# First attention on eight cores: maxima in two slots, scores in three single banks, one accumulator bank

## The diff under test

Maxima after the first 14 get two slots of two banks of their own (banks 0 to 3). Scores, shifts and the first two turns share a ring of three single banks (6, 4, 5), with one list, S_RING, that gives the order; each exponential of 128x1024 becomes two of 128x512 while this ring is in use (steps 0 to 111). The last 16 steps take pairs of banks again. Units 0 to 13 are accumulated in bank 7, which is started anew at units 6 and 12. The maxima run 16 steps ahead instead of 14, two of them ahead of the steady loop. In a step TensorE does the value products, then the maxima, then the scores; before it was maxima, value products, scores. The shift is turned at tile 2 of a unit instead of 4 (the last at 2 instead of 3). The last pair but one is now turned by itself, and the last two units are turned with 256 columns each instead of 512. Three products are added to one of the stretches that keep TensorE busy near the start.

```diff
@@ -31,38 +31,61 @@
 PAIRS = H // 2
 UNITS = 2 * PAIRS
 STEPS = UNITS * TILES
-M_AHEAD = 14
 HELPED = 7
+HEAD = 2 * HELPED
+M_AHEAD = 16
+TAIL = STEPS - M_AHEAD
 SHIFT_0 = 11
 STACK_3_AFTER, COPY_LAST = 6, 3
 V_AFTER = {2: (0,), 4: (1,), 7: (2,), 8: (3,), 11: (4,), 12: (5,), 13: (6, 7)}
 WARM_UP, GN_WARM, LN_WARM = 8, 5, 6
 LN_BANK = 3
 
-STACK_WARM, START_WARM = (2, 5, 1, 5), 6
+STACK_WARM, START_WARM = (2, 8, 1, 5), 6
 STEP_WARM = 2
 E_RING = 9
 M_RING = 3
 SLOTS = 3
-RAW_AT, SHIFT_AT, O_TURN_AT, O_COPY_AT, INVERT_AT = 2, 4, 5, 6, 8
+RAW_AT, SHIFT_AT, O_TURN_AT, INVERT_AT = 2, 2, 5, 10
 
 V_LAG = 3
 LAST_UNIT = STEPS - TILES
-LAST_SHIFT_AT = 3
+LAST_SHIFT_AT = 2
 
 V_SLOT = [p % 3 if p < 6 else 0 for p in range(PAIRS)]
 V_ORDER = [p for s in range(3) for p in range(PAIRS) if V_SLOT[p] == s]
 SLOT_PAIRS = [sum(V_SLOT[p] == s for p in range(PAIRS)) for s in range(3)]
 SLOT_FIRST = [sum(SLOT_PAIRS[:s]) for s in range(3)]
 
-OUT_BANK = [6] * 6 + [7] * 6 + [6, 7, 6, 7]
-OUT_HALF = [u % 2 for u in range(12)] + [0, 0, 1, 1]
-OUT_START = (0, 6, 12, 13, 14, 15)
-SHIFT_BANK = [6] + [13 - OUT_BANK[u - 1] for u in range(1, UNITS)]
+OUT_BANK = [7] * 14 + [6, 7]
+OUT_HALF = [u % 2 for u in range(14)] + [0, 0]
+OUT_START = (0, 6, 12, 14, 15)
 SHIFT_COLS = 256
 
-TURNS = (5, 11, 14, 15)
-TURN_BANK_OF = (6, 7, 6, 7)
+TURNS = (5, 11, 13, 14, 15)
+O_TURN_2_AT, O_TURN_3_AT = STEPS - 11, STEPS - 3
+
+M_BANK, S_BANKS, TAIL_BANK = (0, 2), (6, 4, 5), (0, 2, 4)
+
+S_RING = []
+for _i in range(TAIL):
+    S_RING += [("s", _i, 0), ("s", _i, 1)]
+    _u, _kt = divmod(_i, TILES)
+    if _u + 2 < UNITS and _kt == SHIFT_AT:
+        S_RING.append(("shift", _u + 1, 0))
+    if _u - 1 in TURNS[0:2] and _kt in (O_TURN_AT, O_TURN_AT + 1):
+        S_RING.append(("turn", TURNS.index(_u - 1), _kt - O_TURN_AT))
+S_AT = {x: n for n, x in enumerate(S_RING)}
+
...
@@ -165,23 +185,37 @@
             ones = 2 if pair % 3 == 1 else 0
             return 16 * (ones + 4 * ((pair + 2) // 3))
 
-        def slot(item):
-            at = SLOT_BANK[item % SLOTS]
+        def m_slot(b):
+            at = SLOT_BANK[b % SLOTS] if b < HEAD else M_BANK[b % 2]
             return ps[:, at:at + 2, :]
 
-        def slot_free(pe, item):
-
-            before = item - SLOTS
-            if before < 0:
+        def m_free(pe, b):
+
+            if b >= HEAD + 2:
+                pe.wait_ge(z["m_read"], b - 2 - HEAD + 1)
+            elif b >= HEAD:
+                pe.wait_ge(z["m_helped"], (HEAD - 2, HEAD)[b - HEAD])
+            elif b >= SLOTS and (b - SLOTS) % 2 == 0:
+                pe.wait_ge(z["m_over"], b - SLOTS + 2)
+            elif b >= SLOTS:
+                pe.wait_ge(z["m_helped"], b - SLOTS + 1)
+
+        def ring_free(pe, kind, n, part=0):
+
+            at = S_AT[kind, n, part] - len(S_BANKS)
+            if at < 0:
+                if S_BANKS[at] == 6:
+                    pe.wait_ge(z["shiftT_sb"], 1)
+                else:
+                    pe.wait_ge(z["m_over"], HEAD)
                 return
-            if before < 2 * HELPED and before % 2 == 0:
-                pe.wait_ge(z["m_over"], before + 2)
-            elif before < 2 * HELPED:
-                pe.wait_ge(z["m_helped"], before + 1)
-            elif before in M_ITEM:
-                pe.wait_ge(z["m_read"], M_ITEM.index(before) - 2 * HELPED + 1)
+            kind, n, part = S_RING[at]
+            if kind == "s":
+                pe.wait_ge(z["e_done"], 2 * n + part + 1)
+            elif kind == "shift":
+                pe.wait_ge(z["shiftT_sb"], n + 1)
             else:
-                pe.wait_ge(z["e_done"], S_ITEM.index(before) + 1)
+                pe.wait_ge(z["o_read"], 2 * n + part + 1)
 
         @block.sync
         def _(sp):
...
@@ -300,8 +334,8 @@
             for u in range(UNITS):
                 if u + 2 < UNITS:
                     shift(u + 1)
-                if u - 1 in TURNS[0:2]:
-                    normalise(u - 1)
+                if u - 2 in TURNS[0:2]:
+                    normalise(u - 2)
                 for _ in range(PREPARE if u >= PREPARE_FROM else 0):
                     next(prepare, None)
 
...
 
             def shift_out(u):
                 act.wait_ge(z["shiftT_ps"], u + 1)
                 if u:
                     act.wait_ge(z["shift_ld"], 32 * u)
-                nc.scalar.copy(shiftT[:], ps[0:16, SHIFT_BANK[u], SHIFT_COLS:SHIFT_COLS + 64].bitcast(BF16)).then_inc(z["shiftT_sb"], 1)
+                nc.scalar.copy(shiftT[:], ps[0:16, shift_bank(u), SHIFT_COLS:SHIFT_COLS + 64].bitcast(BF16)).then_inc(z["shiftT_sb"], 1)
 
...
+                u, kt = divmod(i, TILES)
+                if u - 1 in TURNS[0:2] and kt == RAW_AT:
+                    raw(u - 1)
                 act.wait_ge(z["s_ready"], i + 1)
                 if i >= E_RING:
                     act.wait_ge(z["pv_done"], i - E_RING + 1)
-                nc.scalar.activation(e_ring[:, i % E_RING], slot(S_ITEM[i]), ACT.Exp).then_inc(z["e_done"], 1)
-                for step, u in extras.get(i, ()):
-                    step(u)
+                if i < TAIL:
+                    for a in range(2):
+                        nc.scalar.activation(e_ring[:, i % E_RING, a, :], ps[:, ring_bank("s", i, a), :], ACT.Exp).then_inc(z["e_done"], 1)
+                else:
+                    at = TAIL_BANK[(i - TAIL) % 3]
+                    nc.scalar.activation(e_ring[:, i % E_RING], ps[:, at:at + 2, :], ACT.Exp).then_inc(z["e_done"], 2)
+                if u + 2 < UNITS and kt == SHIFT_AT:
+                    shift_out(u + 1)
+                if u - 1 in TURNS[0:2] and kt in (O_TURN_AT, O_TURN_AT + 1):
+                    o_copy(u - 1, kt - O_TURN_AT)
 
             act.wait_ge(z["gn_norm"], 1)
             for n in range(NEAR):
...
+                v.tensor_copy(shiftT[:], ps[0:16, shift_bank(u), SHIFT_COLS:SHIFT_COLS + 64].bitcast(BF16)).then_inc(z["shiftT_sb"], 1)
 
             last_shift()
 
             def raw(u):
+                n, columns = TURNS.index(u), 512 if u == UNITS - 3 else 256
+                v.wait_ge(z["pv_done"], TILES * (u + 1))
+                v.wait_ge(z["oT_ps"], min(2 * n, n + 3))
+                v.tensor_copy(o_raw[:, 0:columns], ps[:, OUT_BANK[u], 0:columns]).then_inc(z["o_raw_done"], 1)
+
+            def normalise(u):
+
                 n = TURNS.index(u)
-                v.wait_ge(z["pv_done"], TILES * (u + 1))
-                v.wait_ge(z["oT_ps"], n)
-                v.tensor_copy(o_raw[:], ps[:, TURN_BANK_OF[n], :]).then_inc(z["o_raw_done"], 1)
-
-            def normalise(u):
-
-                n, qc = TURNS.index(u), u % 2
-                v.wait_ge(z["oT_ps"], n + 1)
-                v.wait_ge(z["o_all"], 6)
-                turned = ps[:, TURN_BANK_OF[n], :].rearrange("p (x c) -> p x c", c=32)
-                v.reciprocal(o_inv[:, :, 0:1], turned[:, :, DH:DH + 1]).then_inc(z["o_last"], 1)
-                v.wait_ge(z["o_last"], 3 * (n - 2) + 1)
-                for r in range(2):
-                    x = slice(8 * r, 8 * r + 8)
-                    v.tensor_tensor(o_all[:, 4 * qc:4 * qc + 4, 6 + r, :, :], turned[:, x, 0:DH].rearrange("p (t a) c -> p t a c", a=2),
-                                    o_inv[:, x, 0:1].rearrange("p (t a) c -> p t a c", a=2).broadcast_to([P, 4, 2, DH]), ALU.mult).then_inc(z["o_last"], 1)
-
-            for u in late:
-                invert(u)
+                pair, first, tiles = (6, 0, TILES) if u == UNITS - 3 else (7, 4 * (u % 2), 4)
+                v.wait_ge(z["oT_ps"], n + 4)
+                if n == 2:
+                    v.wait_ge(z["o_all"], 6)
+                turned = ps[:, OUT_BANK[u], 0:64 * tiles].rearrange("p (x c) -> p x c", c=32)
+                v.reciprocal(o_inv[:, 0:2 * tiles, 0:1], turned[:, :, DH:DH + 1]).then_inc(z["o_last"], 1)
+                v.wait_ge(z["o_last"], 2 * (n - 2) + 1)
+                v.tensor_tensor(o_all[:, first:first + tiles, pair, :, :], turned[:, :, 0:DH].rearrange("p (t a) c -> p t a c", a=2),
+                                o_inv[:, 0:2 * tiles, 0:1].rearrange("p (t a) c -> p t a c", a=2).broadcast_to([P, tiles, 2, DH]), ALU.mult).then_inc(z["o_last"], 1)
+
+            raw(UNITS - 3)
+            normalise(UNITS - 3)
             raw(UNITS - 2)
             normalise(UNITS - 2)
 
...
@@ -692,25 +725,32 @@
                 pair, qc = divmod(u, 2)
                 if kt == 0:
                     pe.wait_ge(z["shift_ld"], 32 * (u + 1))
-                item = S_ITEM[i]
-                slot_free(pe, item)
+                if i < TAIL:
+                    for a in range(2):
+                        ring_free(pe, "s", i, a)
+                elif i < TAIL + 2:
+                    pe.wait_ge(z["m_read"], STEPS - HEAD - 1 + i - TAIL)
+                else:
+                    pe.wait_ge(z["e_done"], 2 * max(i - 2, TAIL))
                 for a in range(2):
                     rows = slice(HALF_ARRAY * a, HALF_ARRAY * a + HEAD_ROWS + 2)
```

(113 more changed lines are left out.)

2 lines of the change are left out of this document (removed).

## What the kernel has to compute

```python
def _L0_attn_ref(x, Wq, bq, Wk, bk, Wv, bv, Wo, bo, lq1, lk1, lq2, lk2, gn_w, gn_b):
    b, s, d = x.shape            # 2, 1024, 128
    h, dh = lq1.shape            # 16, 8
    scale = dh ** (-0.5)
    q = (x @ Wq + bq).reshape(b, s, h, dh)
    k = (x @ Wk + bk).reshape(b, s, h, dh)
    v = (x @ Wv + bv).reshape(b, s, h, dh)
    lam = jnp.exp((lq1 * lk1).sum(-1)) - jnp.exp((lq2 * lk2).sum(-1)) + LAMBDA_INIT
    scores = jnp.einsum('bihd,bjhd->bhij', q, k) * scale * lam[None, :, None, None]
    attn = jax.nn.softmax(scores, axis=-1)
    out = jnp.einsum('bhij,bjhd->bihd', attn, v)
    mean = out.mean(axis=(1, 3), keepdims=True)
    var = out.var(axis=(1, 3), keepdims=True)
    normed = (out - mean) * jax.lax.rsqrt(var + EPS)
    normed = normed * gn_w[None, None, :, :] + gn_b[None, None, :, :]
    return normed.reshape(b, s, d) @ Wo + bo
...
x = L0_attn_x                    # [2, 1024, 128]
x = _layernorm(x + _L0_attn_ref(x, ...), axis=-1)
x = _layernorm(x + _L0_ffn_ref(x, ...), axis=-1)   # windowed attention, then 32 experts, 4 for each token
```

## Where the time went without the edit

| what | value |
|---|---|
| time, median of 3 runs | 296.72 us (293.92 to 297.77) |
| the profiled execution | 293.27 us, span 291.5 us |
| granted TensorE clock of the cores | 0.989 to 0.996 |
| PE busy | 273.9 us (94%) |
| VectorE (DVE) busy | 231.2 us (79%) |
| ScalarE (ACT) busy | 202.9 us (70%) |
| maxima on DVE, L526, 114 of 128x1024 | 135.3 us busy, mean 1219 ns, 7.3 us idle before them |
| exponentials on ACT, L422, 128 of 128x1024 | 129.7 us busy, mean 1027 ns, 23.5 us idle before them |

### Its profile

The page is one execution under the profiler, slowest core; times in us unless marked ns, Lnnn a source line. Parts: engine busy times, 40 slices in busy tenths (PEclk is TensorE's granted clock), DMA queues, the critical chain, the costliest instruction groups (busy, mean ns, idle before and its releaser), DMA issues.

```text
span 291.5 us, 6260 instructions; the slowest of 8 cores (287.6 to 291.5 us)
## 1 busy us (share of the span) xinstructions
PE 273.9 (94%) x2321; PEld 125.0 (43%) x2321; DVE 231.2 (79%) x467; ACT 202.9 (70%) x348; POOL 75.3 (26%) x128
## 2 busy tenths in 40 slices
PE   7999899999999989999999999988977999999992
PEld 2334222322222323223223232455546476899991
DVE  0758799999989889999998970358799854989772
ACT  2767688888888878888888899512488953865420
POOL 8040000000030082133200700015477631522100
PEclk9999999999999999999999999999979999999998
DMA  6463223442773000000000000003600000076400
GB/s 154 152 200 134 81 59 118 111 124 77 201 188 92 1 6 0 3 1 3 3 1 3 0 3 5 0 0 81 230 0 3 0 3 0 7 233 236 146 0 18
DMA packets 19945, 19.48 MB, mean 67 GB/s; under 512 B 2936, under 2 KB 16904, under 8 KB 19912
## 3 DMA queue, kind: packets, MB, share of 16 engines
q1 hardware_dynamic: 18796, 18.43, 21.3%
q10 hardware_dynamic: 1120, 0.66, 0.9%
HBM read 15.70 MB, written 3.31 MB: 65 GB/s over the span
## 4 chain that ended last, share of the span: by engine, by line
PE 72%; issue 9%; DVE 7%; DMA 4%; ACT 4%; POOL 3%; SPq 1%; POOLq 0%; DVEq 0%; ACTq 0%
PE ps L719 23%; PE ps L699 13%; PE ps L681 11%; PE ps_w L1275 3%; PE ps_w L1259 2%; PE ps L647 2%; PE ps L639 2%; PE ps_w L1241 2%; PE ps_e L1693 2%; DMA w_attn<-in_w_attn 1%; ACT probs L1058 1%; PE ps_w L1289 1%; DMA q_stack<-qk_rows 1%; PE ps_e L1676 1%; PE ps_e L1680 1%
## 5 line engine op out<-in xcount | busy, mean ns | idle before, releaser
L422 ACT ACTIVATE e_ring<-ps 128x1024 f32<-128x1024 f32 x128 | 129.7, 1027 | 23.5 <-PE ps L699 19.7
L526 DVE TENSOR_REDUCE neg_parts<-ps 128x2 f32<-128x1024 f32 x114 | 135.3, 1219 | 7.3 <-PE ps L681 4.9
L719 PE MATMUL ps<-e_ring,v_stage 128*32 128x256 f32 x1024 | 81.4, 391 | 0.0
L681 PE MATMUL ps<-k_stack,q_stack 48*128 48x512 bf16 x256 | 49.0, 383 | 1.8 <-DMA q_stack<-qk_rows 1.0
L699 PE MATMUL ps<-q_stack,k_stack 50*128 50x512 bf16 x256 | 49.5, 386 | 0.7 <-DMA q_stack<-shiftT 0.7
L699 PEld LDWEIGHTS ps<-q_stack,k_stack 50*128 50x128 bf16 x256 | 12.2, 92 | 52.1 <-issue 29.7
L719 PEld LDWEIGHTS ps<-e_ring,v_stage 128*32 128x32 f32 x1024 | 20.3, 108 | 31.2 <-issue 28.7
L281 POOL CAST shift<-neg_top 128x8 bf16<-128x8 f32 x15 | 2.8, 189 | 99.7 <-DVE neg_top L492 86.5
L681 PEld LDWEIGHTS ps<-k_stack,q_stack 48*128 48x128 bf16 x256 | 12.4, 93 | 24.4 <-ACT e_ring L422 13.0
L1527 ACT ACTIVATE silu<-ps_e 128x256 f32<-128x256 f32 x32 | 12.3, 385 | 14.6 <-PE ps_e L1680 14.5
L1058 ACT ACTIVATE probs<-probs,bias 128x256 f32<-128x256 f32 x32 | 15.9, 500 | 3.5 <-DVE bias L1133 3.4
(11 more groups left out here) (226 smaller groups left out, 373.4 us busy)
## 6 DMA issues: line engine op xcount, KB each, us to landing
w_raw<-in_L_ffn_W_up SPq DMA_DIRECT2D x6, 512.0 KB, 7.5
share_all<-share_rows SPq DMA_DIRECT2D x6, 512.0 KB, 4.8
w_down<-in_L_ffn_W_down SPq DMA_DIRECT2D x4, 512.0 KB, 5.8
qk_rows<-parts SPq DMA_DIRECT2D x4, 384.0 KB, 3.1
k_stack<-qk_rows SPq DMA_DIRECT2D x14, 96.0 KB
q_stack<-qk_rows SPq DMA_DIRECT2D x14, 96.0 KB
qk_rows<-parts SPq DMA_DIRECT2D x4, 256.0 KB, 3.3
parts<-in_L_ffn_W_up SPq DMA_DIRECT2D x4, 256.0 KB, 5.8
```

The source lines that it names most:

```text
L422: nc.scalar.activation(e_ring[:, i % E_RING], slot(S_ITEM[i]), ACT.Exp).then_inc(z["e_done"], 1)
L526: v.tensor_reduce(neg_parts[:].rearrange("p r t c a -> p (r t c) a")[:, at, :], slot(M_ITEM[b]), AX.X, ALU.max, negate=True).then_inc(z["m ...
L681: m = mm(slot(item)[:, a, :], q_stack[rows, pair, q0:q0 + P], k_stack[rows, pair, 512 * c:512 * c + 512], start=True, stop=not less)
L719: m = mm(ps[row:row + 32, bank, at:at + 256].rearrange("p (t q) -> p t q", t=2), v_stage[:, kt, 2 * V_ORDER.index(pair) + a, :], e, start= ...
```

## Measured

The kernel now needs 0.7% more time.

The changed kernel is a little slower: 296.16 us against 294.24 us (medians of 20 runs each), a ratio of 1.007 with a 95% interval of 1.0043 to 1.0097. The kernel before stands at 294.24 us here and not at the 296.72 us of its first three runs. Some executions run in a slower state, in which one die's cores show a lower clock; every ratio here compares executions outside that state.

The account below looks back on a forecast made before the run. The prediction took VectorE's maxima, 1.21 us a step, to set the pace through the first attention. Its terms, -3.8 + 1.9 - 0.8 + 0.3 = -2.4 us, gave 294.3 us, between 290.5 and 298.5.

Parts of the forecast that it names:

- VectorE was to end its last maximum 3.8 us earlier: First attention: 1.6 us of start waits plus about 2.2 us of other waits removed, so VectorE's last maximum ends 3.8 us earlier.
- VectorE sets the pace, so a better ring cannot shorten a quiet step.: First attention: VectorE's maxima run back to back at 1.21 us a step; TensorE can do a step in 1.11 us.
- 1.6 us of waits at the start go, since two maxima are done ahead.: Start of the steady loop: VectorE's waits of 0.62 and 0.98 us should go, with two maxima done before it.
- About 2.2 us of the other waits go.: Steady loop: about 2.2 of the other 5.7 us go, through the earlier shift and maxima not waiting for score-held slots.
- Two more steps at the end cost 1.9 us, the shorter turn gives 0.8 us back.: After the last maximum: 16 steps instead of 14, 0.94 us per exponential, cost 1.9 us; the smaller last turn saves 0.8 us.
- Three more warming products cost 0.3 us.: STACK_WARM: three extra products may be half hidden, costing an estimated 0.3 us.
- Halving the exponential costs little, and a pass round the ring takes some 1.05 us.: ScalarE: two half exponentials take 1.08 us, under the 1.21 us step; ring pass 0.55 + 0.39 us and two handoffs, some 1.05 us.
- The wait for the second half behind a shift: Three single banks: after a shift or a turn, scores wait for the exponential's second half too; no separate cost given.
- The way to the other side that was named: Handoffs, maxima ahead of scores, stretch steps to 1.27 us; 6.7 us lost over 112 steps, about 301 us; slower by over 2% 0.11.

## Looking back

### Why the prediction was wrong

The forecast was 294.3 us, 2.4 us faster than the 296.72 us known then; measured was a ratio of 1.007, about 2 us slower (296.16 us against 294.24 us). That 296.16 us lies inside the stated range of 290.5 to 298.5 us is luck: the median of the first three runs of the kernel before was 2.5 us above that of its 20. VectorE was to end its last maximum 3.8 us earlier; counted from its first 128x1024 reduction it ended it 1.6 us later.

**The main cause is the ring of three single banks.** The scores of a step may be written only when the first half of the exponential just before has been done (ScalarE has read the bank). The pass is 0.39 us of products, 0.595 us of half an exponential and 0.19 us of handoffs and weight load, 1.17 us in all, and TensorE's step is exactly that long, although TensorE can do a step in 1.11 us. Quiet steps did gain by it, as they took 1.21 us before. But shifts and turns go through the same ring. Behind each shift the scores also wait for the second half of the exponential, 0.49 us more, TensorE has no time left to catch up, and a unit of eight steps takes 7 x 1.17 + 1.66 = 9.85 us instead of 9.73 us. With the shift taken out of the ring, and work of nearly the same length on both engines in its place, a unit takes 9.57 us, the loop 137.1 us instead of 140.5 us and the kernel 292.86 us, a ratio of 0.997. With half exponentials of 384 columns the step falls to 1.11 us and the kernel takes 287.64 us.

**The second cause is the longer lead.** Sixteen steps instead of fourteen follow the last maxima. That stretch grew from 13.80 to 15.65 us, and by the same 1.84 us in the kernel before when only its lead was changed. In the measured time this weighs as much as the loop (1.85 us and 1.67 us), but it was foreseen and the loop's loss was not.

**A smaller one is the single accumulator bank.** When it is started anew, at two of the units, the value products wait for ScalarE's copy of it (0.26 us on the profiled core, 0.57 us with the shift out of the ring), and the maxima wait behind them. The prediction had no term for it. No run changed it alone, so its price is not shown. The two units with a turn take 11.13 us instead of 10.68 us, while the one behind the first turn takes 9.85 us instead of 10.43 us.

Step by step:

- *"VectorE sets the pace, so a better ring cannot shorten a quiet step."* Wrong. The prediction took eight instructions in 9.71 us for the engine's limit. VectorE's reductions ran 1.17 us apart after the change and 1.14 us apart with shorter exponentials, though one still lasts 1.22 us from start to end. What kept it at 1.21 us was most likely the old ring of three slots. There, at every second step of a quiet stretch, the maxima's weight load waited for an exponential to leave their slot (timeline of the kernel before, core 7; the first of these two exponentials ended at 121.17 us):

```profile
120.14 2.13 ACT L422 ACTIVATE e_ring<-ps 128x1024 f32<-128x1024 f32 x2 [0.27 <-PE ps L699]
121.22 0.10 PEld L681 LDWEIGHTS ps<-k_stack,q_stack 48*128 48x128 bf16 x2 [0.31 <-ACT e_ring L422]
```

  A row of eight reductions without idle time does not show such waits: they are too short to be printed, and reductions that follow each other freely overlap by 0.08 us (1.22 us long, 1.14 us apart).
- *"1.6 us of waits at the start go, since two maxima are done ahead."* Wrong, and readable in the trace before. The second of the two waits was a load, not a slot: the seventeenth maxima are the first of pair 1. TensorE's timeline before, core 7, and after, core 6:

```profile
32.50 0.39 PE L681 MATMUL ps<-k_stack,q_stack 48*128 48x512 bf16 x2 [0.96 <-DMA q_stack<-qk_rows]
```

```profile
32.50 0.39 PE L714 MATMUL ps<-k_stack,q_stack 48*128 48x512 bf16 x2 [1.47 <-DMA q_stack<-qk_rows]
```

  On these two cores both kernels start these products at 32.50 us, and over all cores the first stretch stayed the same (3.94 us before, 3.89 us after). With pair 0 read in their place the wait was gone, the work up to the head statistics took 1.6 us less and the kernel 293.70 us. So the size was right and what it hung on was not.
- *"About 2.2 us of the other waits go."* Wrong in sign. The wait for a late shift did go (0.58 us of VectorE on the profiled core). So did the wait of 0.88 us behind the first turn. But a wait of 0.26 us behind each shift came in, and the waits around each turn grew from 0.18 + 0.36 + 0.36 = 0.90 us to 0.59 + 0.45 + 0.30 + 0.18 = 1.52 us. In all VectorE waited 8.5 us ahead of its reductions instead of 7.3 us, and the loop took 140.5 us instead of 138.8 us.
- *"Two more steps at the end cost 1.9 us, the shorter turn gives 0.8 us back."* Right: 1.85 us, and 0.65 us for the turn.
- *"Three more warming products cost 0.3 us."* Not shown. The first 128x1024 reduction starts at 27.2 us before and 27.4 us after (medians of the cores), but the cores of one execution lie up to 3.5 us apart there.
- *"Halving the exponential costs little, and a pass round the ring takes some 1.05 us."* The mechanism was right; the pass was mis-sized. It measured 1.17 us, because half an exponential lasts 0.595 us and not 0.55 us (the two in 1.08 us overlap), and the handoffs with the weight load of the scores take 0.19 us. The wait for the second half behind a shift was named and put at nothing; it lengthened the step behind each shift by 0.49 us. This is the step that turned the sign: with the shift out of the ring each unit took 0.28 us less and the kernel 0.997 of the time before.
- The way to the other side that was named (handoffs stretch every step to 1.27 us) came half true: a quiet step got shorter, 1.17 us, and the one behind a shift took 1.66 us, which makes 9.85 / 8 = 1.23 us in the mean.

The order of TensorE's step, whose effect at the start the prediction had no term for, is what keeps the longer lead from costing more. With maxima ahead of value products and warming products, the warming products stood behind the load, at a granted clock of 0.60 over 3 us, and the kernel took 297.91 us instead of 296.16 us; the kernel before, with only its lead set to 16, took 299.96 us.

Taking the lead back does not help as the kernel stands: with a lead of 14, and the shift at tile 4 again, it took 296.73 us. Its tail was 1.1 us shorter, but its loop 0.9 us longer, and the slowest core waited 1.60 us for a late shift.

The Trainium skill (Perfetto Trace Analysis, Optimizing Tensor Performance, Matmuls) says that groups of matmuls should rotate through different PSUM banks, so that reading one out overlaps the next. Both kernels here do so, and the trace agrees (one bank is read out while others are filled); it also shows the limit: with three single banks a step could not be shorter than one pass, 1.17 us. The Trainium skill (PSUM — Partial Sum Buffer, PSUM bank collisions raise a hardware error) adds that waits must guard PSUM by bank and group of 32 partitions, or more simply by bank, and not by address. The kernel guards whole banks, and so a shift of 16 rows and 64 columns takes a whole bank's place in the ring. No run here shows a collision.

### What to carry to other kernels

When a ring of buffers is made shorter, write down its pass (fill, handoff, first read, handoff) and hold it against the step of the slowest engine; then do the same for every rare entry, as an entry that shifts the ring's parity (which half of a step lands in which bank) makes its neighbours wait for a later reader. A wait at the start of a loop must be followed back to its last releaser before any gain is booked on it: if that is a load, a longer lead gains nothing there and is paid for at the end. Keep products that bridge a wait ahead of the wait in the engine's order.

### What the runs showed of the hardware

- Reductions of 128x1024 from PSUM last 1.22 us each in every run, and follow each other 1.21, 1.17 or 1.14 us apart; the distance from start to start, not the duration, tells whether VectorE is full. Whether 1.14 us is the limit is open.
- Half exponentials last 0.595 us (128x512) against 1.04 us for 128x1024, and two in a row end 1.08 us after the start of the first.
- After a wait of 3.33 us TensorE's six warming products took 2.67 us instead of 1.47 us. In the changed kernel one core waited 2.12 us at this place and then ran at a granted clock of 0.50 from 33 to 35 us, while the core that waited 1.47 us kept 1.00.
